# One-hots and weights of the first edge layer on ScalarE, an eight-bank collection, a filter bias preloaded in PSUM

**Profiler page.** How to read it: one execution, slowest core, us unless ns; L and a number is a source line. 1 busy time by engine, 2 the same in 40 slices (tenths; PEclk the granted TensorE clock), 3 DMA queues, 4 the chain that set the end, 5 groups by cost and what they waited for, 6 DMA issues and landing times. The chain is left out here.

```text
span 6929.0 us, 103666 instructions
## 1 busy us (share of the span) xinstructions
PE 5356.1 (77%) x23254; PEld 3680.6 (53%) x23259; DVE 3805.4 (55%) x9378; ACT 1779.0 (26%) x3385; POOL 3793.2 (55%) x3760
## 2 busy tenths in 40 slices
PE   4778888888787999999777868888886466667760
PEld 1445555555545888887566743333332455555550
DVE  7469999999733444444555441111112655555557
ACT  0234444444413555554000340000000100000002
POOL 1146666666514777777000017777775377777770
PEclk8889999999957999999999975555555577777775
DMA  1666666666586777776666134444444432322253
GB/s 54 220 200 192 194 196 195 194 193 192 157 287 196 222 223 220 218 216 202 222 224 220 50 120 105 106 106 106 106 106 123 138 75 74 74 75 75 74 66 79
DMA packets 530929, 1055.35 MB, mean 152 GB/s; under 512 B 146112, under 2 KB 240869, under 8 KB 530861
## 3 DMA queue, kind: packets, MB, share of 16 engines
q0 software_dynamic: 227424, 577.31, 30.3%
q1 hardware_dynamic: 303437, 477.27, 23.0%
HBM read 792.42 MB, written 260.91 MB: 152 GB/s over the span
## 5 line engine op out<-in xcount | busy, mean ns | idle before, releaser
L1958 POOL DMA_INDIRECT e_xr<-xr_tab,e_idst x928 | 976.3, 1052 | 290.6 <-issue 282.5
L1869 PE MATMUL e_ps_m<-e_xs,e_hot 128*128 128x256 f32 x1664 | 965.6, 692 | 214.1 <-DVE e_hot L1890 142.3
L984 POOL DMA_INDIRECT e_kv<-kv_tab,e_isrc x832 | 820.2, 986 | 525.6 <-DVEq L1191 289.0
L1419 POOL DMA_INDIRECT msg_tab<-e_msg,e_ipos x832 | 849.3, 1021 | 307.1 <-issue 182.0
L1841 POOL DMA_INDIRECT e_xs<-hs_tab,e_isrc x832 | 806.2, 969 | 254.4 <-issue 231.4
L1869 PEld LDWEIGHTS e_ps_m<-e_xs,e_hot 128*128 128x128 f32 x1664 | 405.5, 302 | 773.8 <-issue 494.0
L1984 PE MATMUL e_ps_m<-e_pay,e_hot 128*128 128x260 f32 x1856 | 680.5, 545 | 125.2 <-DVE acc L2051 124.9
L1984 PEld LDWEIGHTS e_ps_m<-e_pay,e_hot 128*128 128x128 f32 x1856 | 513.5, 284 | 255.4 <-DVE acc L2051 127.1
L1887 DVE COPY e_off<-off_f 128x8 f32 x104 | 19.1, 183 | 977.3 <-ACT e_agg L1879 963.6
L1664 PE MATMUL c_ps<-c_mg,c_hot 128*128 128x256 f32 x1856 | 434.0, 387 | 140.1 <-DVE acc L1704 116.8
L1569 DVE TENSOR_TENSOR e_msg<-e_ps_f,e_xs 128x512 f32<-128x512 f32 x416 | 287.5, 692 | 447.5 <-PE e_ps_f L1458 447.0
(11 more groups left out here) (316 smaller groups left out, 10967.0 us busy)
## 6 DMA issues: line engine op xcount, KB each, us to landing
c_mg<-msg_tab SPq DMA_DIRECT2D x116, 1032.0 KB
e_rowl<-lo_rows SPq DMA_DIRECT2D x116, 512.0 KB
e_ea<-in_ea20T_dram SPq DMA_DIRECT2D x416, 128.0 KB
e_rowd<-dstf_rows SPq DMA_DIRECT2D x104, 512.0 KB
msg_tab<-pad SPq DMA_DIRECT2D x110, 258.0 KB, 4.3
e_ea<-in_ea64T_dram SPq DMA_DIRECT2D x104, 256.0 KB
e_win<-qs_tab SPq DMA_DIRECT2D x104, 256.0 KB
e_win<-x1s_tab SPq DMA_DIRECT2D x104, 256.0 KB
```

Of the source, the lines that this page charges most:

```text
L984: pool.indirect_dma_start(kv2[:, h % 2, u, :], None, T.kv_tab, bass.IndirectOffsetOnAxis(isrc[:, h, u:u + 1], 0)).then_inc(s_tile[h % 2][u ...
L1419: pool.indirect_dma_start(T.msg_tab, bass.IndirectOffsetOnAxis(ipos[:, h, u:u + 1], 0), msg[:, h % 2 * G + u, :], None).then_inc(s_sent[h ...
L1869: nc.tensor.matmul(ps_a[:, h % 2, 0:H], hot[:, h % 2, u, :], xs4[:, h, u, :], start=(u == 0), stop=(u == G - 1)).then_inc(s_red, 1)
L1958: pool.indirect_dma_start(xr[:, h, u, :], None, T.xr_tab, bass.IndirectOffsetOnAxis(idst[:, h, u:u + 1], 0)).then_inc(s_tile[h], 16)
```

**Old kernel.**

| | us |
|---|---|
| median of three runs | 6917.39 (6916.46 to 6920.67) |
| the profiled execution, its own time / its span | 6930.57 / 6929.0 |
| TensorE, VectorE, ScalarE, GpSimd busy over the span | 5356.1, 3805.4, 1779.0, 3793.2 |
| granted TensorE clock, mean over the span | 0.808 |
| fourth layer's gathers on GpSimd: busy / idle put down to issue | 976.3 / 282.5 |

**Computes.**

```python
# layer 0
dk = silu(edge_attr_64 @ Wdk.T + bdk);  dv = silu(edge_attr_64 @ Wdv.T + bdv)
attn = silu(sum(q[dst] * k[src] * dk, axis=1)) * cosine_cutoff(edge_weight)
out = x + segment_sum(v[src] * dv * attn[:, None], dst) @ Wo.T + bo
# layer 1: col = dst, row = src
filt = silu(edge_attr_20 @ Wf1 + bf1) @ Wf2 + bf2
agg = segment_sum(x[col] * filt, row)
h = silu(agg @ Wu1 + bu1) @ Wu2 + bu2          # then batch norm, residual
# layer 2: normalised sum of h[src] over dst, bias, leaky relu
# layer 3: e = exp(leaky_relu(el[src] + er[dst])), softmax over src, four heads
heads = [segment_sum(w[:, hd:hd+1] * xr[dst], src) for hd in range(4)]
```

**Patch.** In the first edge layer the squared distance between an edge's offset and a partition's number, split into parts that are exact in bf16, comes out of a matmul with five rows, and ScalarE makes the transposed one-hot as relu(1 - distance). VectorE makes the straight one-hots of a group in one unweighted instruction; ScalarE multiplies the messages by the attention. A set-up stage writes the five offset rows. In the second edge layer ScalarE writes the bias into one of four PSUM banks and the filter matmuls accumulate on it. The collection has eight banks, one-hots two groups ahead in pieces of two tiles, and additions between them. The fourth layer mixes its additions with its products. Block numbers are loaded without a check of their bounds.

```diff
-        T.off_rows = dram("off_rows", [1, EP], BF16)
+        T.off_rows = dram("off_rows", [5, EP], BF16)
...
+            nc.vector.memset(ones_b[:], 1.0).then_inc(s_sq, 1)
+            nc.vector.tensor_tensor(square[:], T.off_f[:], T.off_f[:], ALU.mult).then_inc(s_sq, 1)
+            nc.vector.tensor_tensor(node_f[:], T.iota_col[:], T.iota_col[:], ALU.mult).then_inc(s_node, 1)
...
+            nc.vector.tensor_copy(square_i[:], square[:]).then_inc(s_sq, 1)
...
+            for k, mask in enumerate((P * (P - 1), P - 1)):
+                nc.vector.tensor_scalar(part_i[:, k, :], square_i[:], mask, None, ALU.bitwise_and).then_inc(s_cut, 1)
...
+                nc.vector.tensor_copy(part_f[:, k, :], part_i[:, k, :]).then_inc(s_sq, 1)
...
-                nc.tensor.matmul(ps_o, ones_b[0:1, :], offs[:, h, half * 512:(half + 1) * 512], start=True,
+                nc.tensor.matmul(ps_o, T.apart[:], offs[:, h, half * 512:(half + 1) * 512], start=True,
                                  stop=True).then_inc(s_spread, 1)
...
-                    pe.wait_ge(s_hotA, g * G + u + 1)
+                        pe.wait_ge(s_hotA, g + 1)
+                    pe.wait_ge(s_vw, g * G + u + 1)
...
+            def onehots(g, h, half):
+
+                m = (g - 1) * G
+                if half == 0 and (not isinstance(m, int) or m > 0):
+                    act.wait_ge(s_q, m)
+                act.wait_ge(s_spread, g * 2 + half + 1)
+                nc.scalar.activation(hotT[:, h % 2, half * 512:(half + 1) * 512], ps_o, ACT.Relu, bias=one[:],
+                                     scale=-1.0).then_inc(s_hotT, 1)
+
+            def weigh(g, h, us):
+
+                act.wait_ge(s_att, g + 1)
+                for u in us:
+                    nc.scalar.activation(vd2[:, h % 2, u, :], vd2[:, h % 2, u, :], ACT.Copy,
+                                         scale=att2[:, h % 2, 2, u:u + 1]).then_inc(s_vw, 1)
...
             def group(g, b, h, start=False, last=False):
                 filt(g, 0)
+                if not start:
+                    weigh(g - 1, h + 1, range(0, G // 2))
                 filt(g, 1)
+                if not start:
+                    weigh(g - 1, h + 1, range(G // 2, G))
                 if not last:
                     rounded(g + 1, b + (h + 1) // 4, (h + 1) % 4, 0)
                     rounded(g + 1, b + (h + 1) // 4, (h + 1) % 4, 1)
                 filt(g, 2)
+                counts(g, h)
+                if not last:
+                    onehots(g + 1, h + 1, 0)
+                filt(g, 3)
                 if not start:
                     sums(g - 1, h + 1)
-                filt(g, 3)
-                counts(g, h)
+                if not last:
+                    onehots(g + 1, h + 1, 1)
...
-            def onehots(g, h, half):
-                if half == 0:
-                    dve.wait_ge(s_agg, g + 1)
-                    dve.sem_inc(s_go, 1)
-                    nc.vector.tensor_copy(cut2[:, h % 2, :], T.cut[:, ds(g * G, G)]).then_inc(s_cols, 1)
-                    nc.vector.tensor_copy(off2[:, h % 2, :], T.off_f[:, ds(g * G, G)]).then_inc(s_cols, 1)
-
-                dve.wait_ge(s_spread, g * 2 + half + 1)
-                nc.vector.tensor_scalar(hotT[:, h % 2, half * 512:(half + 1) * 512], ps_o, T.iota_col[:], None,
-                                        ALU.is_equal).then_inc(s_hotT, 1)
+            def placed(g, h):
+
+                dve.wait_ge(s_agg, g + 1)
+                dve.sem_inc(s_go, 1)
+                nc.vector.tensor_tensor(hot[:, h % 2], T.iota_row[:, None, :].to_broadcast([P, G, P]),
+                                        T.off_f[:, ds(g * G, G)][:, :, None].to_broadcast([P, G, P]),
+                                        ALU.is_equal).then_inc(s_hotA, 1)
...
             def weigh(g, h):
                 h = h % 2
                 dve.wait_ge(s_rs, g + 1)
-                dve.wait_ge(s_cols, (g + 1) * 2)
-                nc.vector.tensor_tensor(att2[:, h, 2, :], att2[:, h, 1, :], cut2[:, h, :], ALU.mult).then_inc(s_att, 1)
-                dve.wait_ge(s_att, g + 1)
-                for u in range(G):
-                    nc.vector.tensor_scalar(hot[:, h, u, :], T.iota_row[:], off2[:, h, u:u + 1],
-                                            att2[:, h, 2, u:u + 1], ALU.is_equal, ALU.mult).then_inc(s_hotA, 1)
...
                 attention(g, b2, h, 2)
-                if not last:
-                    onehots(g + 1, (h + 1) % 4, 0)
+                placed(g, h)
                 attention(g, b2, h, 3)
-                if not last:
-                    onehots(g + 1, (h + 1) % 4, 1)
                 weigh(g, h)
...
-        ps_f = ph.ps("ps_f", [P, 2, 512])
+        ps_f = ph.ps("ps_f", [P, 4, 512])
...
+            for k in range(4):
+                nc.tensor.matmul(ps_f[:, k, :], none[:, 0:P], none[:], start=True, stop=False,
+                                 skip_group_check=True).then_inc(s_seed, 1)
...
-                pe.wait_ge(s_prod, n + 1)
+                pe.wait_ge(s_bias, n + 1)
                 for v in range(2):
                     e = ((2 * i + v) % 4) * P
-                    o = ps_f2[:, i % 2, v, :]
-                    nc.tensor.matmul(o, hid[:, q, 0, e:e + P], w2[:, 0, :], start=True, stop=False)
-                    nc.tensor.matmul(o, hid[:, q, 1, e:e + P], w2[:, 1, :], start=False, stop=False)
-                    last = nc.tensor.matmul(o, ones_b[:], b2p[:], start=False, stop=True)
+                    o = ps_f2[:, i, v, :]
+                    for c in range(2):
+                        last = nc.tensor.matmul(o, hid[:, q, c, e:e + P], w2[:, c, :], start=False, stop=False,
+                                                skip_group_check=True)
...
+            def biases(n, i):
+                act.wait_ge(s_prod, n + 1)
+                nc.scalar.activation(ps_f[:, i, :], b2w[:].rearrange("p a d -> p (a d)"), ACT.Copy).then_inc(s_bias, 1)
...
                     features(g, i)
+                    if i < 2 or not last:
+                        biases(g * 4 + i + 2, (i + 2) % 4)
...
-        hot = ph.sb("hot", [P, 2, 2 * NL, P])
+        hot = ph.sb("hot", [P, 4, 2 * NL, P])
...
-        ps = ph.ps("ps", [P, NL, 512])
-        ps_t = ph.ps("ps_t", [P, 8, P])
+        ps = ph.ps("ps", [P, 2 * NL, 512])
...
-            def hots(g, b, h, half):
-                if half == 0:
+            dve.sem_inc(s_add, 2 * NL)
+
+            def hots(g, b, h, k):
+                if k == 0:
                     dve.wait_ge(s_ld[h], (b + 1) * 16)
-                    dve.wait_ge(s_sum, g * NL + 3 * NL)
-                u = slice(half * NL, (half + 1) * NL)
-                nc.vector.tensor_tensor(hot[:, h % 2, u, :], T.iota_row[:, None, :].to_broadcast([P, NL, P]),
-                                        mg[:, h, u, ROW - 1:ROW].to_broadcast([P, NL, P]),
+                    dve.wait_ge(s_sum, g * NL + NL)
+                u = slice(k * 2, k * 2 + 2)
+                nc.vector.tensor_tensor(hot[:, h, u, :], T.iota_row[:, None, :].to_broadcast([P, 2, P]),
+                                        mg[:, h, u, ROW - 1:ROW].to_broadcast([P, 2, P]),
                                         ALU.is_equal).then_inc(s_hot, 1)
-            def adds(g, h, blocks, ks):
-                for k in ks:
-                    dve.wait_ge(s_sum, g * NL + k + 1 + 4 * NL)
-                    dve.wait_ge(s_add, g * NL + k + NL)
-                    dve.sem_inc(s_go, 1)
-                    nc.vector.tensor_tensor(T.acc[:, ds(blocks[k], 1), 0:H], T.acc[:, ds(blocks[k], 1), 0:H],
-                                            ps[:, k:k + 1, 0:H], ALU.add).then_inc(s_add, 1)
+            def add(g, h, block, k):
+                dve.wait_ge(s_sum, g * NL + k + 1 + 4 * NL)
+                dve.wait_ge(s_add, g * NL + k + 2 * NL)
+                dve.sem_inc(s_go, 1)
+                nc.vector.tensor_tensor(T.acc[:, ds(block, 1), 0:H], T.acc[:, ds(block, 1), 0:H],
+                                        ps[:, h % 2 * NL + k:h % 2 * NL + k + 1, 0:H], ALU.add).then_inc(s_add, 1)
             def group(g, b, h, last=False):
                 blocks = load_blocks(nc, T, g, mybir.EngineType.DVE)
-                if not last:
-                    hots(g + 1, b + (h + 1) // 4, (h + 1) % 4, 0)
-                adds(g, h, blocks, range(0, 2))
-                if not last:
-                    hots(g + 1, b + (h + 1) // 4, (h + 1) % 4, 1)
-                adds(g, h, blocks, range(2, 4))
-
-            hots(0, 0, 0, 0)
-            hots(0, 0, 0, 1)
+                for k in range(NL):
+                    add(g, h, blocks[k], k)
+                    if not last:
+                        hots(g + 2, b + (h + 2) // 4, (h + 2) % 4, k)
...
-    _, blocks = nc.values_load_multi_w_load_instructions(T.blk[0:1, ds(g * NL, NL)], [engine], min_val=0,
-                                                         max_val=NT - 1)
```

(79 more changed lines are left out.)

103 lines of the change are left out of this document (57 added, 46 removed).

**Estimate beforehand.** Stages run one by one, each bound by whichever engine has no slack: VectorE, TensorE, a TensorE-VectorE shuttle, then GpSimd's gathers. 150 + 90 + 75 - 10 = 305 us off 6917 gives about 6612 us, range 6490 to 6740.

**After the run.** Faster: a run takes 3.8% less time than it did.

The changed kernel took 6652.28 us (median of four runs, 6650.85 to 6659.31) against 6919.03 us, a ratio of 0.9616 with a 95% interval of 0.9601 to 0.9631: 267 us less. The profiled execution has a span of 6657.8 us and a mean granted TensorE clock of 0.796.

What follows compares the result with a forecast made beforehand.

Steps and rivals of the forecast that it cites:

- First edge layer, -150 forecast: VectorE has no slack there; moving one-hots and weights off it takes 14.1 us a group to 12.7, times 104 groups.
- the 1.0 us of handoffs: First edge layer: VectorE could fall to about 11.7 us a group, but passing work between full engines makes it 12.7.
- Second edge layer, -90 forecast: TensorE seems to have no slack; removing its bias matmuls gains 0.9 us a group, times 104, until GpSimd's scatters limit it.
- GpSimd's floor of 9.8 us a group: Second edge layer: scatters need 453.4 us plus 91.4 of issue, 9.8 us a group against 10.7, limiting the gain.
- Collection, -75 forecast: TensorE and VectorE wait on each other over four banks; eight banks loosen this, saving 75 us over the stage.
- the shuttle over four banks: Collection: TensorE waits 97.4 us of 450 for VectorE's additions, VectorE 140.6 us for TensorE; eight banks loosen it.
- Fourth edge layer, 0 forecast: GpSimd's gathers hold the fourth layer, so the change there gives nothing.
- an interleave off GpSimd's path costs nothing: Fourth layer: held by GpSimd's gathers, so mixing VectorE's additions with its products gives nothing, 0 us.
- Setup, +10 forecast: Before the first gather: setting up the extra offset rows adds about 10 us.

**Why the forecast of 6612 us came close, and where its terms were wrong.**

The direction and the size were right (6652 measured, 40 us more than forecast). Of its terms the first held; the next three failed, the second and fourth layers by 80 and 37 us of gain that did not come, the collection by 72 us more than forecast. That they nearly cancelled is luck.

**Main cause.** VectorE held the two stages that gave the gain, and the change took work off it in both: its one-hots and weights in the first edge layer (157 us), and in the collection the run-time check, in VectorE's own instruction stream, that four block numbers a group lie within bounds (147 us, of which the check left out by itself gives 128). The fourth layer took 37 us back, because more of GpSimd's gathers start inside VectorE instructions that read both operands from SBUF.

**First edge layer, -150 forecast, -157 measured: right.** The step was that VectorE had no slack, that moving its one-hots and weights off it would pay until other engines filled up, and that handoffs would hold the group at 12.7 us. 1322.4 us over 104 groups is 12.7. VectorE's busy time fell from 1334 to 1093 us, 2.3 us a group where 2.4 were forecast. Putting only the weights back on VectorE made the layer 57 us longer. But the 1.0 us of handoffs in a group's 12.7 was a guess with no row behind it, and that it fitted is in part luck: the same work in another order took 12.3. What ends it now was not named: a ring in which ScalarE's silus, weightings and rounding and then VectorE's second half follow each other. Moving ScalarE's rounding ahead of half of its weightings, the same work, took 46 us off; leaving out eight matmuls a group took nothing off (1322.2 us), though TensorE showed as busy in 1272 of 1322 us. The Trainium skill, "Perfetto Trace Analysis", section "Identifying the Most-Contended Engine", says that the share of time in which matmuls show as busy is not a good measure of how close TensorE is to its limit, since they are pipelined; the run without those eight matmuls agrees: 1136 us busy, and the same time.

**Second edge layer, -90 forecast, -10 measured: the failed step is GpSimd's floor of 9.8 us a group.** It counted each scatter's busy time and the gaps put down to issue, 453.4 + 91.4 us for 444 scatters. But a gap of 0.30 us stands ahead of every scatter, also where VectorE's semaphore took the name:

```profile
2499.68 1.08 POOL L1419 DMA_INDIRECT msg_tab<-e_msg,e_ipos  x1 [0.30 <-issue]
...
2501.05 1.28 POOL L1419 DMA_INDIRECT msg_tab<-e_msg,e_ipos  x1 [0.30 <-DVE e_msg L1569]
...
2502.64 0.97 POOL L1419 DMA_INDIRECT msg_tab<-e_msg,e_ipos  x1 [0.30 <-issue]
```

(GpSimd's timeline of the kernel before.) With 0.30 us ahead of each of 444, 453.4 + 133 us make 10.6 us for eight scatters, of a group's 10.8: there were 0.2 us to gain and not 0.9. After the change 451.7 + 135 us for 449 scatters make 10.45 of 10.7. In the whole layer, before as after, all but eight of the 832 scatters start 0.30 us behind the one ahead of them. So GpSimd held the layer in the kernel before already, and the bias matmuls that went did not, although they waited for nothing and TensorE showed as busy in 1109 of 1120 us. The 10 us came with shorter scatters: their mean over the layer went from 1021 to 1007 ns, 12 us in 832; why, no run shows. Leaving out eight further matmuls a group gave 1093.0 us, where the five kernels with the layer as changed took 1098.1 to 1109.0.

**Collection, -75 forecast, -147 measured: the failed step is the shuttle over four banks.** The forecast took the idle time of TensorE and VectorE for waits on each other, which more banks loosen. VectorE's idle time ahead of the one-hots, 168 us over the stage put down to TensorE, was mostly the time of loading and checking four block numbers a group. The kernel before with nothing changed but the check left out took 6793.4 us, ratio 0.9816, and its collection 424 us instead of 552. The changed kernel with four banks had the same 405 us as with eight. The check put back into the changed kernel made the collection 77 us longer. So the check is worth 128 us when it goes first and 77 when it goes last; the finer order with its earlier one-hots is worth the remaining 19 or, together with the banks, 70. With the check gone the banks add nothing. The diff showed the argument that drops the check; the forecast gave it no price, and its 75 us lie close to the 70 by luck: 52 of them are VectorE's waits of one addition for the one before it (53.1 us before, 1.4 with the new order and the check). What ends the collection now, with TensorE showing as busy in 402 of 403 us, was not tested.

**Fourth edge layer, 0 forecast, +37 measured: the failed step is that an interleave off GpSimd's path costs nothing.** GpSimd does hold that layer, but VectorE's order sets how long its gathers take: their mean grew from 1052 to 1093 ns, and 41 ns times 928 is 38 us. With the old order back the layer took 1282.6 us. With VectorE's one-hot reading one operand from PSUM it took 1280.0 us, new order and all. A gather is longer when it starts inside a VectorE instruction with both operands in SBUF; with the additions in between, such instructions catch more gathers: 445 of 928 took more than 1 us, against 233 before. The Trainium skill, "SBUF — State Buffer", section "Who interferes with whom", says that VectorE and GpSimd share a pair of ports and that a VectorE instruction with two inputs in SBUF contends with a GpSimd instruction that reads SBUF. The trace agrees: a gather that started inside such a one-hot took 1.37 us, and 0.94 inside the same one-hot with one operand in PSUM.

**Setup, +10 forecast, +3 measured:** mis-sized, and small.

**What to carry to other kernels.**

An idle gap that a profile ascribes to another engine should be set against that engine's own end in the timeline; where the end does not fit, look for register loads and checks, which the profile does not count as busy, and price them like any instruction. A fixed gap ahead of an engine's instruction, 0.30 us ahead of GpSimd's scatters here, belongs to its cost whichever semaphore takes the name. For an engine that issues gathers, ask what its neighbour is reading when a gather starts: the order and the operands of VectorE's work changed a stage that VectorE did not bound.

**What the runs showed of the hardware that was not expected.**

- In the collection, loading four block numbers with their checks kept VectorE some 1.3 us a group from work (3503.57 to 3504.89 in the timeline of the kernel before); without the checks all idle time ahead of the one-hots was 64.1 us over the stage, against 192.3 with them.
- In the fourth layer of the kernel before a GpSimd gather took 0.94 us with VectorE idle, and 1.97 us where it started inside two products in a row with both operands in SBUF (at 6020.07). Beside two additions with one operand in PSUM (at 6000.64) it took 0.94, and so did one that started together with a one-hot with both operands in SBUF (at 6001.89).
- ScalarE's product of 256 columns from SBUF by a scalar per partition took 494 ns on average, its copy of 256 columns out of PSUM 376, so the copy was a poor price for it. The Trainium skill, "ScalarE: Activation LUTs", section "What ACT_TABLE_LOAD costs", gives 186 ns, 0.833 ns a column and 93 ns for a pointer operand, an estimate of 492 ns; the trace agrees.
